# Joining spectral products on VectorE, one inverse matmul per slab, and a reordered opening of two convolution layers

## The diff under test

1. The products are joined before the inverse. ScalarE copies the imaginary half of q's spectrum (partitions 64 to 127) to `q_imaginary` and the real half to both halves of `q_real`. VectorE makes two half products into `other`, one full product into `joined`, and adds them. The inverse is one fp32 matmul on `joined`. The forward and inverse tables are set up for that.
2. At the opening of a layer, slab 1's centre is written by ScalarE and VectorE straight into its slot and not moved there by DMA.
3. TensorE runs the taps of slab 1's blocks 0 and 1 before the last rows of slab 0, all of slab 1 before the spectrum of slab 0, and the taps of slab 2's blocks 0 and 1 before the inverse of slab 0. ScalarE copies q, k and v of slab 2's blocks 0 and 1 out ahead of slab 0's normalisation.
4. In layer 1 the building of layer 2's weights is spread otherwise over VectorE and ScalarE, and two DMAs of ones (`rows_in`, `cols_in`) are issued later.

```diff
             if phase and o == 1:
-                eng.wait_ge(second_centre, 16 * 3 * phase)
+                eng.wait_ge(second_act, phase)
+                eng.wait_ge(parts, phase * PAIRS + 1)
...
+        def conv_out(o, b):
+            return ps_f[b - 2] if o == 0 and b >= 2 else ps_f[b + 2] if o == 1 and b < 2 else ps_qkv[b % 2]
...
             pool.wait_ge(gn_ready, NORM1 + 1)
-            for t in (rows_in, cols_in):
-                pool.dma_start(t[C:HALF, :, :], d["ones_rows"]).then_inc(ones_in, 16)
             for l in range(2):
                 pool.wait_ge(parts, (l + 1) * PAIRS + 1)
-                move_centre(pool, l + 1, 1)
                 move_middle(pool, l + 1, 1)
...
             def first_conv(l):
...
+                pe.wait_ge(staged, (l + 1) * SLABS + 2)
+                for b in range(2):
+                    for p in range(TAPS):
+                        pe.matmul(conv_out(1, b)[:, 0:3 * CQ], pass_pixels(p, 1, b), w_conv[l][:, p, :], start=(p == 0), stop=False)
                 pe.wait_ge(ones_set, 4 * l + 1)
...
             def inverse(l, i):
-                pe.wait_ge(prod_done, PRODUCTS * (i + l * PIECES) + 1)
+                pe.wait_ge(joined_done, i + l * PIECES + 1)
...
-                pe.matmul(inverse_out(i)[:, span(i, CQ)], inverse_dft[0], alike[:, span(i, CQ)], start=True, stop=False)
-                pe.wait_ge(prod_done, PRODUCTS * (i + l * PIECES + 1))
-                pe.matmul(inverse_out(i)[:, span(i, CQ)], inverse_dft[1], crossed[:, span(i, CQ)], start=False, stop=True).then_inc(inv_done, 1)
+                pe.matmul(inverse_out(i)[:, span(i, CQ)], inverse_dft, joined[:, span(i, CQ)], start=True, stop=True).then_inc(inv_done, 1)
...
                 for o in range(SLABS):
...
+                    if o == 1:
+                        conv_rows(l, 1, [0, 1])
+                        conv(l, 1, 2)
+                        conv(l, 1, 3)
+                        spectrum(l, 0)
+                    elif o == 2:
+                        conv_taps(l, 2, [0, 1])
+                        inverse(l, 0)
+                        conv_rows(l, 2, [0, 1])
+                        spectrum(l, 1)
+                        conv(l, 2, 2)
+                        inverse(l, 1)
+                        turn(l, 0)
+                        conv(l, 2, 3)
...
             def first_copies(phase):
...
+                if phase:
+                    act.wait_ge(edge_hi, phase + 1)
+                    act.copy(taps[HALF:HALF + WHOLE, 1, 1], xh[HALF:HALF + WHOLE, 0])
+                    act.copy(taps[HALF + WHOLE:128, 1, 1], xh[HALF:HALF + WHOLE, 0]).then_inc(second_act, 1)
...
             def save_xs(l, i):
...
-                act.copy(q_freq[:, span(i, CQ)], spectrum_out(i, 0)).then_inc(xs_ready, 1)
+                real, imaginary = spectrum_out(i, 0)[0:HALF, :], spectrum_out(i, 0)[HALF:128, :]
+                act.copy(q_imaginary[HALF:128, span(i, CQ)], imaginary).then_inc(imaginary_ready, 1)
+                act.copy(q_real[0:HALF, span(i, CQ)], real)
+                act.copy(q_real[HALF:128, span(i, CQ)], real).then_inc(xs_ready, 1)
...
                 for o in range(SLABS):
+                    if o != 2:
+                        run(normalise, l, o - 2)
+                    save_qkv(l, o, 0)
+                    if o in (1, 2):
+                        save_qkv(l, o, 1)
+                    if o == 1:
+                        save_qkv(l, o, 2)
+                        save_qkv(l, o, 3)
+                    if o == 2:
+                        normalise(l, 0)
+                    run(save_xs, l, o - 1)
...
-                split_x(xm[HALF:, 0], slice(HALF, 128), 0).then_inc(parts, 1)
+                split_x(taps[0:HALF, 1, 1] if phase else xm[HALF:, 0], slice(HALF, 128), 0).then_inc(parts, 1)
...
             def multiply(l, i):
...
+                imaginary = q_imaginary[HALF:128, at]
+                dve.wait_ge(imaginary_ready, m + 1)
+                dve.wait_ge(f_done, 2 * m + 2)
+                dve.scalar_tensor_tensor(out=other[0:HALF, at], in0=imaginary, scalar=selects[HALF:128, 5:6], in1=k_freq[HALF:128, :], op0=ALU.mult, op1=ALU.mult).then_inc(prod_done, 1)
+                dve.tensor_tensor(other[HALF:128, at], imaginary, k_freq[0:HALF, :], ALU.mult).then_inc(prod_done, 1)
                 dve.wait_ge(xs_ready, m + 1)
...
-                dve.tensor_tensor(alike[:, at], q_freq[:, at], k_freq, ALU.mult).then_inc(prod_done, 1)
-                for own, other in ((slice(0, HALF), slice(HALF, 128)), (slice(HALF, 128), slice(0, HALF))):
-                    dve.tensor_tensor(crossed[own, at], q_freq[own, at], k_freq[other, :], ALU.mult).then_inc(prod_done, 1)
+                dve.tensor_tensor(joined[:, at], q_real[:, at], k_freq, ALU.mult).then_inc(prod_done, 1)
+                dve.wait_ge(prod_done, PRODUCTS * (m + 1))
+                dve.tensor_tensor(joined[:, at], joined[:, at], other[:, at], ALU.add).then_inc(joined_done, 1)
...
                 stage_first(l + 1)
+                stage(l + 1, 1)
+                mask_ones(l + 1, 0, 0)
+                mask_ones(l + 1, 1, STAGED - 1)
                 stage_pair(l + 1, 1)
                 if l == 0:
-                    build_product(2, 0)
-                    build_product(2, 1)
-                    build_product(2, 2)
-                stage(l + 1, 1)
+                    for j in range(BUILD_PIECES):
+                        build_product(2, j)
+                stage(l + 1, 2)
...
-                    if l == 0 and o == 2:
-                        build_combined(2, 3)
+                    if l == 0 and 1 <= o < BUILD_PIECES:
+                        build_combined(2, o)
```

More of the change, by code:

```diff
@@ L78, in build @@
         eps, zero = put("eps", 1), put("zero", 1)
-        first_consts = put("first_consts", 128 + 5 + 3 * PAIRS + W + 2 * SLABS)
-        here = np.cumsum([0, 128, 5, 3 * PAIRS, W, 2 * SLABS])
+        first_consts = put("first_consts", 128 + 6 + 3 * PAIRS + W + 2 * SLABS)
+        here = np.cumsum([0, 128, 6, 3 * PAIRS, W, 2 * SLABS])
         groups, selects, edge_mask, ones_row, ones_mask = [first_consts[:, int(a):int(b)] for a, b in zip(here, here[1:])]
@@ L109, in build @@
         dft = put("dft", 2, 128, dtype=F32R)
-        eye_and_inverse = put("eye_and_inverse", 3, 128)
-        eye, inverse_dft = eye_and_inverse[:, 0, :], [eye_and_inverse[:, 1 + n, :] for n in range(2)]
-        q_freq, alike, crossed, z = put("q_freq", BLOCKS * CQ), put("alike", BLOCKS * CQ), put("crossed", BLOCKS * CQ), put("z", 2, BLOCKS, CQ)
+        eye_and_inverse = put("eye_and_inverse", 2, 128)
+        eye, inverse_dft = eye_and_inverse[:, 0, :], eye_and_inverse[:, 1, :]
+        q_real, q_imaginary, joined, other, z = put("q_real", BLOCKS * CQ), put("q_imaginary", BLOCKS * CQ), put("joined", BLOCKS * CQ), put("other", BLOCKS * CQ), put("z", 2, BLOCKS, CQ)
         yt_hi, yt_lo = put("yt_hi", SLAB, dtype=F32R), put("yt_lo", SLAB, dtype=F32R)
@@ L188, in build @@
         parts, t_ready, c_ready = sem("parts"), [sem(f"t_ready{k}") for k in range(SLOTS)], [sem(f"c_ready{k}") for k in range(SLOTS)]
-        second_centre, second_rows = sem("second_centre"), sem("second_rows")
+        second_act, second_rows = sem("second_act"), sem("second_rows")
         att_conv, att_half, att_evac, gram_done, mix_ready = sem("att_conv"), sem("att_half"), sem("att_evac"), sem("gram_done"), sem("mix_ready")
@@ L453, in move_centre @@
             k, e, h = o % SLOTS, (o // 2) % 2, HALF * (o % 2)
-            done = second_centre if phase and o == 1 else t_ready[k]
+            done = t_ready[k]
             eng.dma_start(taps[0:HALF, k, 1].bitcast(F32), xm[h:h + HALF, e].bitcast(F32)).then_inc(done, 16)
@@ L468, in move_middle @@
             done = second_rows if o == 1 else c_ready[k]
-            src = xm[h + WHOLE:h + C, e] if o else taps[WHOLE:C, k, 1]
+            src = xm[h + WHOLE:h + C, e] if o > 1 else taps[WHOLE:C, k, 1]
             for dy in range(2):
@@ L675, in _ @@
                         split_scan_weights(2 * o - 1)
+                    if l == 0 and o == 4:
+                        for t in (rows_in, cols_in):
+                            pool.dma_start(t[C:HALF, :, :], d["ones_rows"]).then_inc(ones_in, 16)
                     if o == SLABS - 1:
@@ L825, in first_conv @@
             def first_conv(l):
-                banks = [ps_qkv[0], ps_qkv[1], ps_f[0], ps_f[1]]
+                banks = [conv_out(0, k) for k in range(BLOCKS)]
                 for part in range(2):
@@ L853, in conv, with conv_taps, conv_rows @@
                     return
+                conv_taps(l, o, [k])
+                conv_rows(l, o, [k])
+            def conv_taps(l, o, blocks):
                 m = o + l * SLABS
-                blocks = [k] if o > 2 or k > 1 else [0, 1] if k == 0 else []
-                if k == 0:
+                if blocks[0] == 0:
                     pe.wait_ge(staged, (l + 1) * SLABS + o + 1)
                 for b in blocks:
```

(65 more changed lines are left out.)

12 lines of the change are left out of this document (1 added, 11 removed).

## The program it belongs to

```python
def _L1_conv_ref(x, w_hidden, b_hidden, w_dw, b_dw, gamma, beta, w_out, b_out):
    hidden = _conv2d(x, w_hidden, b_hidden)                      # 48 -> 288, 1x1
    qkv = _conv2d(hidden, w_dw, b_dw, groups=C6, padding='SAME') # 3x3 depthwise
    q, k, v = jnp.split(qkv, 3, axis=1)                          # 96 channels each
    q_patch = q.reshape(B, C2, hp, wp, PATCH, PATCH)
    k_patch = k.reshape(B, C2, hp, wp, PATCH, PATCH)
    out = jnp.fft.irfft2(jnp.fft.rfft2(q_patch) * jnp.fft.rfft2(k_patch), s=(PATCH, PATCH))
    out = out.reshape(B, C2, H, W)
    normed = (out - mu) / jnp.sqrt(var + EPS) * gamma + beta     # over channels
    return _conv2d(v * normed, w_out, b_out)

x = x + _L0_conv_ref(_gn(x), ...)   # attention over channels
x = x + _L1_conv_ref(_gn(x), ...)
x = x + _L2_conv_ref(_gn(x), ...)
x = x + _L3_conv_ref(_gn(x), ...)   # scans over rows and columns
```

## Where the time went without the edit

| | us |
|---|---|
| median of 3 runs | 404.03 (403.38 to 404.96) |
| profiled execution, its own time | 403.16 |
| its span on the slowest core | 401.4 |
| TensorE busy (share of the span) | 359.3 (90%) |
| VectorE busy | 283.1 (71%) |
| ScalarE busy | 189.1 (47%) |
| GpSimd busy | 215.3 (54%) |

### Its profile

The page is one execution under the profiler, slowest core; times in us unless marked ns, Lnnn a source line. Parts: engine busy times, 40 slices in busy tenths (PEclk is TensorE's granted clock), DMA queues, the critical chain, the costliest instruction groups (busy, mean ns, idle before and its releaser), DMA issues.

```text
span 401.4 us, 13485 instructions; the slowest of 8 cores (397.3 to 401.4 us)
## 1 busy us (share of the span) xinstructions
PE 359.3 (90%) x5033; PEld 327.9 (82%) x5033; DVE 283.1 (71%) x1280; ACT 189.1 (47%) x561; POOL 215.3 (54%) x446
## 2 busy tenths in 40 slices
PE   3679998689999997579999997599999999999996
PEld 3579993677888994569898885399999999999995
DVE  5847855897966759725676658677777777777775
ACT  3657637685655555527665554483124451111110
POOL 7235760345776685052655555355555545556764
PEclk9969999699999999599999999689999987999999
DMA  5864634353232100071332100000000000000101
GB/s 141 221 146 115 147 99 134 74 122 65 57 58 57 17 1 2 8 160 46 72 62 57 17 0 2 3 4 4 4 4 6 4 4 5 3 5 4 32 25 31
DMA packets 14931, 20.24 MB, mean 50 GB/s; under 512 B 8361, under 2 KB 9417, under 8 KB 14834
## 3 DMA queue, kind: packets, MB, share of 16 engines
q1 hardware_dynamic: 12928, 14.20, 16.0%
q0 software_dynamic: 1568, 4.84, 4.8%
q10 hardware_dynamic: 370, 0.35, 0.3%
HBM read 7.00 MB, written 0.79 MB: 19 GB/s over the span
## 4 chain that ended last, share of the span: by engine, by line
PE 46%; POOL 16%; DVE 15%; issue 12%; DMA 5%; ACT 3%; POOLq 1%; SPq 0%; DVEq 0%; ACTq 0%
POOL below L707 14%; PE bank L863 13%; PE bank L786 7%; PE bank L958 5%; PE bank L888 3%; PE bank L870 3%; DMA taps<-xh 3%; PE bank L980 2%; PE bank L899 2%; PE bank L897 2%; DMA x_rows<-in_x 2%; PE bank L917 2%; PE bank L746 2%; PE bank L909 1%; ACT z L1199 1%
## 5 line engine op out<-in xcount | busy, mean ns | idle before, releaser
L958 PE MATMUL bank<-fronts,w_part 112*128 112x32 bf16 x2274 | 117.8, 182 | 3.8 <-DVE fronts L1648 1.7
L707 POOL TENSOR_TENSOR below<-fronts 112x64 f32<-112x64 f32 (+1 forms) x256 | 74.8, 292 | 63.9 <-DVE fronts L1678 57.9
L958 PEld LDWEIGHTS bank<-fronts,w_part 112*128 112x128 bf16 x2274 | 92.1, 97 | 7.2 <-DVE fronts L1678 2.3
L980 PE MATMUL bank<-fronts,w_part 112*128 112x64 bf16 (+1 forms) x1155 | 81.3, 198 | 0.0
L863 PE MATMUL bank<-w_conv,taps 128*128 128x288 f32 x504 | 77.3, 299 | 2.6 <-ACT v_ring L1183 1.5
L1678 DVE TENSOR_TENSOR fronts<-bank,below 112x32 f32<-112x32 f32 x508 | 76.6, 187 | 3.2 <-POOL below L707 1.0
L863 PEld LDWEIGHTS bank<-w_conv,taps 128*128 128x128 f32 x504 | 70.2, 188 | 4.2 <-issue 1.7
L980 PEld LDWEIGHTS bank<-fronts,w_part 112*128 112x128 bf16 x1155 | 58.7, 99 | 0.0
L615 POOL TENSOR_TENSOR qk_lo<-qk_now,qk_hi 128x384 fp32r<-128x384 f32 x30 | 31.7, 1057 | 41.2 <-ACT v_ring L1183 36.1
L1179 ACT CAST qk_hi<-bank 128x192 fp32r<-128x192 f32 x60 | 20.0, 334 | 33.2 <-PE bank L870 29.0
L1014 PE MATMUL bank<-fronts,one_part 112*128 112x128 bf16 (+3 forms) x196 | 33.7, 229 | 0.3 <-DVE fronts L1678 0.3
(11 more groups left out here) (214 smaller groups left out, 680.4 us busy)
## 6 DMA issues: line engine op xcount, KB each, us to landing
taps<-xm SPq DMA_DIRECT2D x19, 160.0 KB, 2.5
taps<-xh SPq DMA_DIRECT2D x31, 80.0 KB, 2.5
taps<-xm SPq DMA_DIRECT2D x21, 63.0 KB, 2.6
taps_c<-taps SPq DMA_DIRECT2D x14, 80.0 KB, 2.5
taps_c<-taps SPq DMA_DIRECT2D x14, 72.0 KB, 2.6
raw<-in_raw_small SPq DMA_DIRECT2D x1, 720.0 KB, 7.1
raw<-in_taps SPq DMA_DIRECT2D x1, 720.0 KB, 9.2
raw<-in_raw_small POOLq DMA_DIRECT2D x1, 720.0 KB, 4.6
```

Of the source, the lines that this page charges most:

```text
L707: pool.tensor_tensor(below[0:SPAN, s % BELOWS, at:, :], fronts[0:SPAN, s % FRONTS, at:2, 1:1 + U], upper(s, at, 2 - at)[:, :, 1:1 + U], AL ...
L958: mm = pe.matmul(out, w_part[part][0:SPAN, 3 * way + du, :], front[:, :, du:du + U], start=first and du == 0, stop=last and du == 2, skip_ ...
L980: pe.matmul(rest_out(m, part, len(piece)), w_part[order][0:SPAN, 3 * way_to(m - LAG * part) + du, :], front[:, :, du:du + U], start=order ...
```

## Forecast, written ahead of the run

TensorE was taken to set the time in the layer stages. Off: 9.1 us of matmuls and 4.0 of opening waits; on: 8 of new waits and 0.7 for GpSimd's chain; 404.0 - 4.4 = 399.6 us, range 396.0 to 403.6.

## Measured

Change in run time: +0.55%.

The changed kernel took 405.29 us (median of 13 runs, 404.26 to 408.04) against 404.03 us in 13 runs of the kernel before: a ratio of 1.0055, 95% interval 1.0035 to 1.0075. It is slower by half a per cent, where 1.1% less was forecast. The two medians alone give 1.0031; the ratio with its interval is what is used from here on. It is taken over fast runs alone: in a few runs the cores of one half of the chip went slower, and those are left out.

A forecast was written before the change was run, and what follows sets the result against it.

The forecast's parts named there:

- One inverse matmul less is 0.65 us in 14 full slabs, 9.1 us.: Layer stages, TensorE: one of each full slab's two inverse matmuls goes, 14 x 0.65 = 9.1 us off; half slabs count 0.
- The three waits of the openings go, 4.0 us.: Layer openings: TensorE's stops before or in slab 1, 1.46 us in layer 1, 1.00 and 1.55 in layer 2, disappear.
- A new wait before slab 1's inverse, 3.5 us per layer and a little more in layer 1, 8 us.: Openings: slab 1's products come about 6.8 us after slab 0's inverse, TensorE has some 3.3 us of work; 8 us lost.
- Inside a layer the products end 0.4 us before TensorE asks; 0.7 us is lost to GpSimd's chain in layer 1.: Inside layers: copies and products finish about 0.4 us early; layer 1's shorter slab makes GpSimd's chain tight, 0.7 us taken off.
- The rival named as strongest: Late chain carried into slabs 2 and 3, every inverse waits 0.6 us: about 406.5 us; slower by over 0.5%: chance 0.07.

## Afterwards

### Why the prediction was wrong

The main cause of the measured +0.55%: joining the products on VectorE makes the way from the spectrum to the inverse about 2.5 us longer, and at the opening of each layer (from its first convolution to slab 1's transposes) only one block of convolution, about 1.7 us, stands there to cover it. TensorE waits, and in most cores it then goes on at half clock. With the two products kept apart in the first two slabs of each layer, and nothing else undone, the kernel took 0.9948 of the time of the kernel before instead of 1.0055, about 4.3 us less, with four more inverse matmuls.

Neither part of the change makes the kernel slower by itself. The joined products alone in the kernel before gave a ratio of 1.0009 (0.9978 to 1.0039), the rest of the change with the old products 0.9963 (0.9934 to 0.9992), both together 1.0055 (1.0035 to 1.0075). The wait of TensorE before slab 1's inverse shows how they meet (us, median of eight cores, layer 1 and layer 2):

| kernel | wait before slab 1's inverse |
|---|---|
| before | 0.26, 0.26 |
| before, with the joined products alone | 2.38, 2.33 |
| changed, with the old products | 1.36, 1.37 |
| changed, with the old order of the stages | 2.38, 2.32 |
| changed | 3.85, 3.79 |
| changed, products kept apart in the first two slabs | 1.36, 1.37 |

The joined products are worth 2.1 us of it in the old order and 2.4 to 2.5 in the new, the new order 1.1 to 1.5.

- "One inverse matmul less is 0.65 us in 14 full slabs, 9.1 us." This is the step with the largest single miss, 3.2 us. The size holds where TensorE is the limit: inside layer 2 a slab went from about 9.35 to 8.70 us. It does not hold for 14 slabs. Four of the 14 matmuls lie in layer 1 behind its opening, where 1.9 us were to come off in all, and there the way from slab 1's transposes to slab 6's took 44.90 us instead of 43.57. Six lie in the openings, where TensorE was idle for 6.0 us more than before (2.5 and 2.9 us before, 6.6 and 4.8 after), so that the openings became 3.8 us longer in spite of them. A slab's gain can't be multiplied by the number of slabs in which TensorE does the same work; it counts for those where nothing else is near its limit.
- "The three waits of the openings go, 4.0 us." They went, and in layer 2 the rest of the change without the joined products brought 1.8 us (36.87 to 35.05 us for the opening). In layer 1 new waits took their place (37.12 to 37.49 us). That kernel took 0.9963 of the time before, about 1.5 us, not 4.
- "A new wait before slab 1's inverse, 3.5 us per layer and a little more in layer 1, 8 us." This wait was rightly foreseen and nearly of that size, 3.85 and 3.79 us, but its terms were off and partly made up for each other. From slab 0's inverse to slab 1's it was put at 6.8 us and took 8.7 in layer 2 and 10.65 in layer 1; the copies and products in it, put at 2.7, took 3.7. TensorE's own work in between, put at 3.3 us, was 4.2. The same late chain stopped TensorE at a second place, before slab 2's third block, for 2.55 us in layer 1 and 0.70 in layer 2 (1.76 and 0.60 with the old products). That wait ended with ScalarE's copies of slab 2's first two blocks, which the prediction named and gave no price; ScalarE began them only after it had stood 3.34 us for slab 0's statistics. Part of the excess is one instruction: the add of the two products took 1.36 us in layer 1 and 1.27 us in layer 2 where it takes 0.56 to 0.60 us in most other slabs. And the prediction laid the wait on the new order alone: with the old order put back the kernel was as slow (ratio 1.0051), and 2.3 us of the wait stayed.
- The half clock was not in the sum at all: waits were priced as waits only. Behind the wait of 3.8 us in layer 2 seven of the eight cores went on at half clock. The core that did not needed 5.89 us for what took 8.27 us in another with the same wait, 2.4 us less. With otherwise useless matmuls in the waits, the clock stayed full and the kernel took 0.9976 of the time before, about 3.2 us less than the changed kernel. Not all of this is new: the kernel before also ran at half clock for about 3.4 us behind the first wait of layer 1 in five of eight cores.
- "Inside a layer the products end 0.4 us before TensorE asks; 0.7 us is lost to GpSimd's chain in layer 1." In layer 2 it nearly held: from slab 1's transposes to slab 6's, where four inverse matmuls or 2.6 us fall away, 2.2 us came off (43.97 to 41.82 us). In layer 1 it did not: 1.3 us were lost where 1.9 were to be gained. Of these 3.2 us, 1.7 are two pieces of side work that the change moved: combining weights on VectorE in slab 3 and two DMAs of ones on GpSimd in slab 4 (44.90 to 43.16 us with them elsewhere, though the whole kernel did not get faster, ratio 1.0076). The remaining 1.5 us have no cause shown. They don't come from the moved work: with the joined products alone in the kernel before, the stretch took 42.96 us, 0.6 less than before and not 2.6.
- The rival named as strongest (every slab's inverse waits 0.6 us on VectorE and the stall stays, 406.5 us) came near the time by luck: layer 2's inner slabs show no such wait. Its own terms don't give that time either: 9.1 and 4.0 us off, 8 and 14 x 0.6 on are 407.3 us.

By stretches, forecast and measured: openings +0.1 and +3.8 us (8 us of new waits, 4.0 of old ones and six matmuls or 3.9 us off), rest of layer 1 -1.9 and +1.3 us, rest of layer 2 -2.6 and -2.2 us, all else 0 and -0.3 us. In the openings 2.0 of the 3.7 us missed are idle time (6.0 us more, where 8 less 4.0 were forecast) and 1.6 are busy time (2.3 us less, where the six matmuls are 3.9). The half clock is the likely reason for the second, but no run separates it from the rest in this sum. So the main cause of the outcome, the wait at the openings, was for the larger part in the forecast; what was missed is layer 1's inner slabs, the rest of the waits and the half clock.

### What to carry to other kernels

When work moves from the bottleneck engine to others, look first at where the pipeline is short (its first slabs), since there the other engines' latency is covered least: a form with two matmuls of which the first can start early beat one matmul that needs everything. Both forms can live in one kernel, each where it is better. A wait of TensorE can cost more than its own length: here the half clock behind a wait of 3.8 us took another 2.4 us. Half clock ahead of a wait cost nothing. A change of two parts should be measured in its parts: here each was harmless alone.

### What the runs showed of the hardware

How long the half clock lasts differs between cores that run the same program: in layer 1 of the changed kernel it stood at 0.50 for 10.2 us in two cores (in one from about 97 to 107 us, around waits of 2.55 and 2.59 us) and for 3.4 us in the other six, and in layer 2 one core kept the full clock through a wait of 3.80 us.

The add with both inputs in SBUF is slow when it meets a GpSimd operation that is already under way. Timelines of VectorE and GpSimd in the changed kernel, opening of layer 2:

```profile
196.00 1.27 DVE L1552 TENSOR_TENSOR joined<-joined,other 128x384 f32<-128x384 f32 x1
```

```profile
195.87 0.99 POOL L634 TENSOR_TENSOR z<-z,v_ring 128x384 f32<-128x384 f32 x1
```

It is issued at 196.00, GpSimd's multiplication ends at 196.86, and the add ends 0.41 us after that; in most other slabs it takes 0.56 to 0.60 us in all. The rule holds across the kernels: of 640 such adds in the six profiled kernels that have them (eight cores each), 200 took 0.65 us or more, and 199 of these ended 0.41 us, give or take 0.04, after a GpSimd operation that was under way when they began. The multiplications before it, with one input in PSUM, took 0.55 us in spite of GpSimd. This is what the Trainium skill says in "SBUF — State Buffer", section "Who interferes with whom": a VectorE instruction with two SBUF inputs and a GpSimd instruction that reads SBUF exclude each other. The trace agrees, at 0.7 us for this meeting. The old form of the products had one input in PSUM throughout.

A copy of half the partitions is no cheaper on ScalarE: each of the three copies of 64x384 took 0.47 us, the single one of 128x384 0.48 us in most slabs and 0.55 us in the openings, so the split form takes about 1.5 us of ScalarE (98.94 to 100.40) for what one copy did.
